# A new order of the same instructions on five engines, in the Mamba-2 mixer of a two-layer network

**Profile.** How to read it: one execution, slowest core, us unless ns; L and a number is a source line. 1 busy time by engine, 2 the same in 40 slices (tenths; PEclk the granted TensorE clock), 3 DMA queues, 4 the chain that set the end, 5 groups by cost and what they waited for, 6 DMA issues and landing times. The chain is left out here.

```text
span 608.9 us, 7012 instructions; the slowest of 8 cores (591.6 to 608.9 us)
## 1 busy us (share of the span) xinstructions
PE 497.7 (82%) x2320; PEld 327.3 (54%) x2320; DVE 438.0 (72%) x594; ACT 359.3 (59%) x481; POOL 230.6 (38%) x168
## 2 busy tenths in 40 slices
PE   4656897799979989969887979996963869984996
PEld 4333346346536745734643654473631768873894
DVE  4448889968987997698879877988621546566633
ACT  2428688477557587567755845895920437973211
POOL 2200546453453345164550454175240141775100
PEclk9859899999989899899998988997976979996898
DMA  6907599669859958955993796394595697600000
GB/s 181 333 8 191 152 185 235 195 128 211 276 138 201 277 172 158 284 180 147 225 276 95 181 319 209 104 232 148 131 265 173 176 298 223 210 2 0 2 1 34
DMA packets 37779, 105.91 MB, mean 174 GB/s; under 512 B 5600, under 2 KB 11360, under 8 KB 36336
## 3 DMA queue, kind: packets, MB, share of 16 engines
q1 hardware_dynamic: 28672, 66.11, 36.7%
q0 software_dynamic: 6912, 24.19, 21.0%
q10 hardware_dynamic: 2160, 15.17, 6.7%
HBM read 72.56 MB, written 8.72 MB: 133 GB/s over the span
## 5 line engine op out<-in xcount | busy, mean ns | idle before, releaser
L1155 PE MATMUL m_p_in<-m_xn,m_w 128*128 128x512 f32 (+2 forms) x640 | 238.1, 525 | 31.1 <-DVE m_cv L719 27.0
L1155 PEld LDWEIGHTS m_p_in<-m_xn,m_w 128*128 128x128 f32 x640 | 127.0, 205 | 119.9 <-issue 110.0
L277 ACT ACTIVATE q_left<-q_count 128x1024 f32<-128x1024 int8 (+2 forms) x112 | 112.7, 1020 | 24.7 <-DMA q_acc<-q_left 22.8
L719 DVE SCALAR_TENSOR_TENSOR m_cv<-m_p_in,m_cp,m_cv 128x511 f32<-128x511 f32 (+2 forms) x144 | 97.1, 694 | 29.0 <-ACT m_cv L976 28.1
L270 ACT ACTIVATE q_count<-q_w 128x1024 int8<-128x1024 f32 (+2 forms) x112 | 112.4, 1011 | 1.6 <-DMA m_dn<-in_dn 1.6
L296 POOL DMA_DIRECT2D q_acc<-q_left x48 | 43.6, 915 | 118.3 <-ACT q_left L277 49.9
L976 ACT ACTIVATE m_cv<-m_p_in,m_cp 128x512 f32<-128x512 f32 (+1 forms) x48 | 35.4, 736 | 66.5 <-PE m_p_in L1155 66.5
L1155 PE MATMUL m_p_ou<-m_ow,m_y 128*128 128x512 f32 x128 | 64.4, 650 | 9.9 <-DVE k_sacc L830 9.6
L636 POOL TENSOR_TENSOR m_exc<-m_exc,m_cv 128x1024 f32<-128x1024 f32 x16 | 41.4, 2608 | 76.1 <-ACT m_cv L984 76.1
L290 DVE TENSOR_TENSOR q_acc<-q_acc,q_left 128x1024 f32<-128x1024 f32 (+2 forms) x48 | 66.4, 1384 | 0.0
L1155 PEld LDWEIGHTS m_p_ou<-m_ow,m_y 128*128 128x128 f32 x128 | 26.6, 211 | 41.1 <-issue 40.7
(11 more groups left out here) (185 smaller groups left out, 710.9 us busy)
## 6 DMA issues: line engine op xcount, KB each, us to landing
m_w<-in_w SPq DMA_DIRECT2D x40, 512.0 KB, 11.3
q_acc<-q_left POOLq DMA_DIRECT2D x30, 512.0 KB, 7.8
m_ow<-in_ow SPq DMA_DIRECT2D x16, 512.0 KB, 11.9
m_dab<-dat SPq DMA_DIRECT2D x16, 512.0 KB, 11.3
m_exc<-exc SPq DMA_DIRECT2D x16, 512.0 KB, 8.6
q_acc<-q_left POOLq DMA_DIRECT2D x12, 448.0 KB, 4.7
q_w<-in_w ACTq DMA_DIRECT2D x5, 1024.0 KB, 10.8
dq_rows<-q_acc ACTq DMA_DIRECT2D x5, 1024.0 KB, 3.9
```

The source lines that it names most:

```text
L277: act.activation(self.slot(self.left, m, self.ring), self.slot(self.count, m, self.counts), ACT.Relu, bias=self.both[self.pair(m)], scale= ...
L719: dve.scalar_tensor_tensor(out=out, in0=bank("conv", g, j)[:, first + begin - d:first + width - d], scalar=kept.cp[:, g, j, TAPS - 1 - d:T ...
L1155: last = pe.matmul(out, stat(k), mov(k), start=(k == 0), stop=(k == KD - 1))
```

**Old kernel.**

| | before |
|---|---|
| time, median of 3 runs | 608.99 us (608.67 to 612.11) |
| the profiled execution | 610.73 us; span 608.9 us on its slowest core |
| spans of the 8 cores | 591.6 to 608.9 us |
| TensorE busy | 497.7 us (82%) |
| VectorE busy | 438.0 us (72%) |
| ScalarE busy | 359.3 us (59%) |
| GpSimd busy | 230.6 us (38%) |
| DMA bytes | 105.91 MB, 174 GB/s on average |

**Task.**

```python
x = L0_attn_hidden_states                              # (4, 512, 512)
xn = _layernorm(x)
# mixer: 64 heads of 64, 8 groups, state of 128, causal convolution of 4 taps
proj = einsum('bld,pd->blp', xn, in_proj_w)            # gate | x, B, C | dt
xBC = silu(conv_bias + sum_k pad(hbc)[k:k + L] * conv_weight[:, k])
state = state * dA_t + dtx_t * B_t                     # for each token
y_t = einsum('bhpn,bhn->bhp', state, C_t)
y = y + x * D
yn = y * rsqrt(mean(y * y over the group) + EPS) * norm_weight * silu(gate)
s = einsum('bli,di->bld', yn, out_proj_w)
# feed-forward: weights go through NF4 quantisation in blocks of 64
dq1, dq2, dq3 = nf4_quant_dequant(w1), nf4_quant_dequant(w2), nf4_quant_dequant(w3)
x = x + s * silu((silu(xn @ dq1.T) * (xn @ dq2.T)) @ dq3.T)
# second layer: attention over a token's 32 heads of 16, and a 16-expert feed-forward (top 2)
```

**Change tried.** No instruction is added or dropped; the steps of the prologue, of the loop over groups and of the last two groups stand in another order on each engine. Steps named for a group outside 0 to 7 emit nothing, and some such lines are gone. The core of the diff, for the steps that issue work:

```diff
 # VectorE, the loop over groups
                 code_adds(at, at + 1)
                 weigh_x(i, 0)
                 code_adds(at + 1, at + 2)
-                gated(i - 1)
                 variance(i - 1)
                 code_adds(at + 2, at + 3)
+                gated(i - 1)
+                code_adds(at + 3, at + 4)
+                weigh_x(i, 1)
                 tap(i + 1, 0, 1)
-                weigh_x(i, 1)
                 tap(i + 1, 0, 2)
-                code_adds(at + 3, at + 4)
                 tap(i + 1, 0, 3)
+                code_adds(at + 4, at + 5)
+                code_adds(at + 5, at + 6)
+                weigh_x(i, 2)
                 tap(i + 1, 1, 1)
-                code_adds(at + 4, at + 5)
-                weigh_x(i, 2)
                 mix(i, 0)
-                code_adds(at + 5, at + 6)
                 tap(i + 1, 1, 2)
                 tap(i + 1, 2, 1)
                 tap(i + 1, 1, 3)
                 tap(i + 1, 2, 2)
+                tap(i + 1, 2, 3)
                 code_adds(at + 6, at + 7)
-                tap(i + 1, 2, 3)
+                weigh_x(i, 3)
                 code_adds(at + 7, at + 8)
+                code_adds(at + 8, at + 9)
+                add_out(i - 1, 0)
                 mix(i, 1)
-                code_adds(at + 8, at + 9)
+                tap(i + 1, 3, 1)
                 next_state(i)
-                tap(i + 1, 3, 1)
-                weigh_x(i, 3)
+                tap(i + 1, 3, 2)
                 code_adds(at + 9, at + 10)
-                tap(i + 1, 3, 2)
+                code_adds(at + 10, at + 11)
                 tap(i + 1, 4, 1)
                 tap(i + 1, 3, 3)
-                add_out(i - 1, 0)
                 tap(i + 1, 4, 2)
+                scan(i + 1, 0)
+                code_adds(at + 11, at + 12)
                 skip(i)
-                code_adds(at + 10, at + 11)
                 tap(i + 1, 4, 3)
-                code_adds(at + 11, at + 12)
+                scan(i + 1, 1)
                 tap(i + 1, 5, 1)
+                tap(i + 1, 5, 2)
                 add_out(i - 1, 1)
-                tap(i + 1, 5, 2)
-                scan(i + 1, 0)
                 tap(i + 1, 5, 3)
                 code_adds(at + 12, at + 13)
-                scan(i + 1, 1)
 # VectorE, the last two groups
                 code_adds(at, at + 2)
                 weigh_x(i, 0)
-                gated(i - 1)
...
+                code_adds(at + 2, at + 3)
+                code_adds(at + 3, at + 4)
                 variance(i - 1)
...
+                weigh_x(i, 1)
                 code_adds(at + 4, at + 5)
-                weigh_x(i, 1)
                 code_adds(at + 5, at + 6)
+                code_adds(at + 6, at + 7)
+                code_adds(at + 7, at + 9)
                 weigh_x(i, 2)
...
                 mix(i, 0)
...
+                code_adds(at + 9, at + 10)
                 next_state(i)
                 weigh_x(i, 3)
...
+                gated(i - 1)
                 mix(i, 1)
                 skip(i)
...
+                add_out(i - 1, 0)
                 add_out(i - 1, 1)
 # TensorE, the loop over groups
                 convolved(i + 1, 0)
+                turn_b(i, 0)
                 turn_x(i, 1)
+                turn_b(i, 1)
                 convolved(i + 1, 1)
-                turn_b(i, 0)
-                turn_b(i, 1)
...
                 project(i - 1, 0)
+                turn_x(i, 3)
                 to_state(i, 2)
-                turn_x(i, 3)
...
                 out_y(i, 1)
+                project(i - 1, 1)
                 convolved(i + 1, 5)
-                project(i - 1, 1)
 # GpSimd, the loop over groups
                 sum_squares(i - 1)
                 code_adds(at + 1, at + 2)
-                decay_c(i, 0)
+                code_adds(at + 3, at + 7)
                 code_adds(at + 2, at + 3)
                 inverse_root(i - 1)
+                decay_state(i)
+                decay_c(i, 0)
                 decay_c(i, 1)
-                code_adds(at + 3, at + 7)
-                decay_state(i)
                 code_adds(at + 7, at + 13)
 # GpSimd, the last two groups
+                code_adds(at, at + 1)
+                code_adds(at + 1, at + 2)
+                code_adds(at + 2, at + 5)
                 square(i - 1)
-                code_adds(at, at + 1)
                 sum_squares(i - 1)
...
```

More of the change, by code:

```diff
@@ L586, in _ @@
             load_conv(0, 2)
+            load_conv(1, 0)
             load_dab(0, 0)
+            load_gate(0, 0)
+            load_conv(1, 1)
             load_exc(0, 0)
-            load_gate(0, 0)
-            load_conv(1, 0)
-            load_exc(0, 1)
             load_dab(0, 1)
-            load_conv(1, 1)
             load_conv(1, 2)
             load_dab(1, 0)
+            load_exc(0, 1)
             for i in range(GROUPS - 1):
                 load_dab(i + 1, 1)
+                load_conv(i + 2, 0)
                 load_gate(i, 1)
+                load_gate(i + 1, 0)
                 load_exc(i + 1, 0)
-                load_conv(i + 2, 0)
+                load_conv(i + 2, 2)
+                load_conv(i + 2, 1)
+                load_down(i, 1)
+                load_down(i, 0)
                 load_exc(i + 1, 1)
[L602 to L605, removed]
                 load_dab(i + 2, 0)
-                load_down(i, 0)
             for i in range(GROUPS - 1, LAST):
@@ L611, in _ @@
                 load_down(i, 1)
-                load_dab(i + 2, 0)
                 load_down(i, 0)
@@ L692, in _ @@
                 at = QFIRST + QSTEPS * i
+                code_adds(at, at + 1)
+                code_adds(at + 1, at + 2)
+                code_adds(at + 2, at + 5)
                 square(i - 1)
-                code_adds(at, at + 1)
                 sum_squares(i - 1)
-                code_adds(at + 1, at + 2)
                 decay_c(i, 0)
-                code_adds(at + 2, at + 5)
+                decay_state(i)
+                inverse_root(i - 1)
+                code_adds(at + 9, at + 13)
                 decay_c(i, 1)
-                code_adds(at + 5, at + 8)
-                inverse_root(i - 1)
-                code_adds(at + 8, at + 9)
-                decay_state(i)
-                code_adds(at + 9, at + 13)
         @block.vector
@@ L845, in _ @@
             dve.wait_ge(kept.const_ld, 48)
-            code_adds(0, 1)
             tap(0, 0, 1)
@@ L850, in _ @@
             tap(0, 0, 3)
-            code_adds(1, 2)
             tap(0, 1, 1)
             tap(0, 1, 2)
+            code_adds(0, 1)
             tap(0, 1, 3)
+            code_adds(1, 2)
+            tap(0, 2, 1)
             state_weights()
-            tap(0, 2, 1)
+            code_adds(2, 3)
             tap(0, 2, 2)
@@ L859, in _ @@
             low_rows()
-            code_adds(2, 3)
             tap(0, 3, 1)
             tap(0, 3, 2)
+            code_adds(3, 4)
             tap(0, 3, 3)
+            tap(0, 4, 1)
             scan(0, 0)
-            tap(0, 4, 1)
-            code_adds(3, 4)
             tap(0, 4, 2)
             tap(0, 5, 1)
-            code_adds(4, 5)
             tap(0, 5, 2)
             tap(0, 4, 3)
+            tap(0, 5, 3)
+            code_adds(4, 5)
             scan(0, 1)
-            tap(0, 5, 3)
             for i in range(GROUPS - 1):
@@ L926, in _ @@
                 weigh_x(i, 0)
-                gated(i - 1)
-                tap(i + 1, 2, 2)
+                code_adds(at + 2, at + 3)
+                code_adds(at + 3, at + 4)
                 variance(i - 1)
[L930 to L934, removed]
+                weigh_x(i, 1)
                 code_adds(at + 4, at + 5)
-                weigh_x(i, 1)
                 code_adds(at + 5, at + 6)
+                code_adds(at + 6, at + 7)
+                code_adds(at + 7, at + 9)
                 weigh_x(i, 2)
-                code_adds(at + 6, at + 7)
-                tap(i + 1, 4, 2)
                 mix(i, 0)
[L942 to L947, removed]
+                code_adds(at + 9, at + 10)
                 next_state(i)
                 weigh_x(i, 3)
-                tap(i + 1, 4, 1)
-                tap(i + 1, 5, 1)
-                code_adds(at + 9, at + 10)
+                gated(i - 1)
                 mix(i, 1)
                 skip(i)
-                tap(i + 1, 2, 1)
-                tap(i + 1, 5, 2)
-                code_adds(at + 10, at + 11)
+                add_out(i - 1, 0)
                 add_out(i - 1, 1)
@@ L1051, in _ @@
             act.wait_ge(kept.const_ld, 48)
+            evacuate(0, 0)
             code_counts(0, 1)
-            evacuate(0, 0)
             code_counts(1, 2)
+            code_left(0, 2)
             evacuate(0, 1)
+            code_counts(2, 4)
+            evacuate(0, 2)
+            code_left(2, 3)
             decays()
[L1058 to L1062, removed]
             evacuate(0, 3)
             code_left(3, 4)
+            code_counts(4, 5)
             code_left(4, 5)
@@ L1068, in _ @@
                 at = QFIRST + QSTEPS * i
```

(76 more changed lines are left out.)

**Forecast.** The prediction saw no single engine bounding the loop, TensorE (46.77 us of 50 busy) and VectorE (44.25) holding each other up. From 609 us it took 14 for the loop, zero for the prologue, and added 6 for the end: 601 us, range 589 to 614.

**Effect.** The edit saved 6.5% of the run time.

The kernel takes 570.22 us (569.85 to 574.13, 4 runs) against 610.55 us for the kernel before, timed beside it: a ratio of 0.9351, with a 95% interval of 0.9293 to 0.9410. The profiled execution took 574.13 us, its span is 572.3 us on the slowest core. I had predicted 601 us, range 589 to 614.

What follows compares the result with a forecast made beforehand.

Steps and rivals of the forecast that it cites:

- the three terms of the sum: Whole kernel: loop 14 us gained over seven groups, prologue zero, end 6 us lost; 609 - 14 + 6 = 601 us.
- The loop: Loop over groups: more independent VectorE work before its three waits gives 2 us a group back, 14 us over seven groups.
- VectorE's waits of 6.7 us a group: Loop: VectorE's waits for evacuated banks, the gate's silu and projected rows, 40.2 us over nearly six groups; a third expected back.
- The limit: Loop: TensorE, busy for 46.77 us of a 50 us stretch, limits the gain to 2 us a group.
- The prologue: Start of the kernel, before the loop: counted as zero gain.
- The end: After the loop: group 7's gating and both projections follow the last code scaling; last add at 479.5 against 473.6, 6 us lost.
- the start of the scaling: End: the last code scaling, at 463.17 us before, starts 3 us sooner, at 460.2, as code adds come earlier in group 7.
- The rival that I named: Loop gains nothing as TensorE's work fills the group, end loses 6 or 9 us: about 616 us; slower by over 1%: 0.18.

**Why the prediction had the direction right and the size wrong.**

The time fell from 610.55 to 570.22 us, a ratio of 0.9351. I had forecast 601 us: faster, but a fifth of the gain. The main cause of the gain is the loop over groups, where new lists of TensorE, VectorE and ScalarE fit each other: the six groups between the squares of group 0 and of group 6 fell from 300.7 to 277.2 us on the median core, as VectorE's waits in them fell from 40.6 to 25.3 us and its busy time from 257.9 to 250.1 us. Of the three terms of the sum two were mis-sized and one had the wrong sign.

- **The loop, forecast at 14 us for seven groups (2 us a group): size too small, six groups gave 23.5 us (3.9 a group).** I took the gain from VectorE's waits of 6.7 us a group and expected a third of them back, limited by TensorE. On the slowest cores the six groups lost 17.0 us of VectorE's waits (45.3 to 28.3) and 4.8 us of its busy time (258.5 to 253.7), 21.8 us in all. The wait for the gate's silu went from 11.7 us to nothing and that for projected rows from 8.4 us to nothing; the wait for evacuated banks only fell from 21.8 to 18.9. The limit was no limit: TensorE's busy share of the stage rose from 90% (274.0 of 305.8 us) to 94% (266.4 of 284.0).
- **What I gave to VectorE's list belongs to three lists together.** I expected the waits to shrink because VectorE has independent work in front of them. That reason is not borne out: with VectorE's list alone put back into its old order the waits for the gate's silu and for projected rows stayed away, and the wait for banks grew to 51.7 us. With that list back the six groups took 306.6 us, with ScalarE's alone 309.5, with both 310.8, with TensorE's alone 290.7, and with GpSimd's alone 277.4; with all five old they took 300.7. So three of these mixtures have a longer loop than either kernel, and no share of the gain belongs to VectorE or ScalarE alone. What a mixture costs is waits: with TensorE's, VectorE's or ScalarE's old list in it VectorE's busy time stayed within 247 to 255 us on the median core, and its waits rose to 36 to 61 us. For the old ScalarE list the trace shows where they come from, a wait at the head of another list: ScalarE stood, at one place, 6.82 us at the evacuation of a unit that TensorE now projects later, and VectorE waited for remainders of the codes that stand behind, 46.2 us (32.8 + 13.4) of such waits between 97 and 400 us. The Trainium skill's page "PSUM — Partial Sum Buffer", section "Engine vs sequencer instructions", states the order behind this: the queues of ScalarE, VectorE and GpSimd are strict first in, first out. The trace agrees, by that 6.82 us gap, behind which a copy and a count then ran without a wait. That TensorE's new list is what the two old lists together do not fit is argued from its own waits there (20.5 us at the transposes of B); no run put back all three.
- **The prologue, counted as zero: it gave 9.9 us.** In the old order VectorE's first code add stood ahead of the first three taps and waited 11.18 us (5.6 to 11.2 on the eight cores) for a remainder, which ScalarE computed only behind other work, and TensorE then waited 6.14 us for the bank. With the prologue alone put back, a wait of 10.4 us returned, the squares of group 0 moved from 96.3 to 109.0 us, and the loop absorbed none of it (277.0 us). The page before had this wait, in the idle column of the first code add's line (11.2 us, released by ScalarE); I passed over it.
- **The end, forecast at 6 us lost: up to the tail's start it gained 8.1 us.** I saw rightly that gating of group 7 and both projections now come behind the last scaling of the codes: from that scaling to the tail it takes 17.0 us (419.24 to 436.27) where it took 10.8 (463.17 to 473.96). The step that failed is the start of the scaling, from which I took 3 us off. Counted from the squares of group 6 it came 12.4 us earlier (38.7 us behind them, where it was 51.1). The last accumulating transfer is issued 28.6 us behind the squares (at 409.19) where it was 43.1 us (at 455.23), and the scaling no longer waits for transfers, where it waited 12.30 us. With the last two groups alone put back it waited 13.95 us again, and the stage took 61.8 us where it takes 54.2. What this is worth in total is not settled: that run's ratio to the kernel before was 0.9359, as good as the whole change, and its tail ran 3.4 us shorter, for a reason that the runs do not show.
- **The rival that I named, that TensorE's own work fills the group, did not come about:** TensorE was busy for 94% of the shorter stage. Another explanation, that GpSimd's products fall where they slow VectorE less, was real in its detail but not in its effect: with GpSimd's loop put back, VectorE's code add took 1386 ns on average, where it takes 1215 ns (slowest cores), and the six groups took 277.4 us, where they take 277.2.

**What to carry to other kernels.**

Where each engine works through a fixed list, a wait is owned by two lists: move an operation on one engine together with the operations that feed it and that it frees on the others, and do not judge a new order by changing one engine's list alone (here one old list in the new set cost more than the loop had gained, for two of the five engines). Size such a change from the waits of the engine that is nearly always either busy or waiting: its waits plus its busy time are the stage (here they accounted for all of the 21.8 us). Go through the single long waits of the prologue and the end as well: the prologue, with one wait of 6 to 11 us at the head of a list, was a quarter of the gain.

**What the runs showed of the hardware that was not expected.**

A VectorE operation on 128x32 elements took 5.60 us in the kernel after, where the same line takes 0.19 us in four of the six groups. Three GpSimd operations ran beside it, the first begun before it, and it ended with the last of them (timeline of the kernel after):

```profile
202.97 1.32 POOL L641 TENSOR_TENSOR m_state<-m_state,m_tot 128x512 f32<-128x512 f32 x1
203.35 5.60 DVE L251 SCALAR_TENSOR_TENSOR q_safe<-q_max 128x32 f32<-128x32 f32 x1
203.97 4.92 POOL L635 TENSOR_TENSOR m_exc<-m_exc,m_cv 128x1024 f32<-128x1024 f32 x2
```

It lasts until 208.95 us, and the two products of GpSimd end at 208.89. It took 5.59 to 5.60 us on seven of the eight cores; on core 3, where it began at 197.46, 0.04 us ahead of GpSimd's first operation, it took 0.19 us. A short operation can so cost as much as the long ones beside it, and a VectorE that a profile shows as busy can be a held one.

The Trainium skill's page "SBUF — State Buffer", section "Who interferes with whom", says that a VectorE instruction with two inputs in SBUF contends with a GpSimd instruction that reads SBUF, over a pair of ports that they share, and calls that pair an exclusive lock. The trace agrees, by these 5.60 us: the operation takes both its inputs from SBUF. That section of the Trainium skill also says that the order of issue decides which of the two is blocked. The 0.19 us of core 3 agree; the 5.60 us do so only in part, as two of the three GpSimd operations that held it began after it.
